# Contracting a pair of 77-key heads as 128 rows plus a stacked remainder

### Which function is being tuned?

```python
xs = layernorm(state, ln_gamma, ln_beta)      # state: (32, 512, 512)
xc = layernorm(context, ln_gamma, ln_beta)    # context: (32, 77, 512)
q = split_heads(xs @ Wq + bq)                 # 16 heads of 64
k = split_heads(xc @ Wk + bk)
v = split_heads(xc @ Wv + bv)
scores = jnp.einsum('bhqd,bhkd->bhqk', q, k) * scale
attn = jax.nn.softmax(scores, axis=-1)
o = jnp.einsum('bhqk,bhkd->bhqd', attn, v)
out = o.transpose(0, 2, 1, 3).reshape(B, S, 1024) @ Wo + bo + state
```

### What does the change do?

The two heads' 77 keys are laid out as one row of 154. The first 128 of them (77 of head A, 51 of head B) are transposed as one block and contracted against one value tile of 128 rows, in which the rows of A fill the columns of A and the rows of B those of B. The last 32 columns (26 new keys of head B and 6 that are already counted, whose value rows are zero) are transposed as a second block. That block stands three times in a tile of 96 rows (high, high, low part of the probabilities) against the high, low and high part of the values, so that one matmul makes the three passes. A batch's values come in with five transfers instead of one. ScalarE writes the remainder's high part twice; VectorE casts the remaining values once a batch and subtracts for their low part.

```diff
-        v_in = sb(st, "v_in", [KEYS, PAIRS, 2, DH])
-        v_s = sb(st, "v_s", [KEYS, 2, PAIRS, PV], F32R)
-        prob = sb(st, "prob", [P, 2, QT, 2, KEYS])
-        pT_s = sb(st, "pT_s", [KEYS, 2, 2, 2, S], F32R)
+        v_in = sb(st, "v_in", [P, PAIRS, P])
+        v_s = sb(st, "v_s", [P, 2, PAIRS, P], F32R)
+        vr_in = sb(st, "vr_in", [3 * REST, PAIRS, DH])
+        vr_s = sb(st, "vr_s", [3 * REST, PAIRS, P], F32R)
+        prob = sb(st, "prob", [P, 2, QT, W2])
+        pT_s = sb(st, "pT_s", [P, 2, 2, S], F32R)
+        pR_s = sb(st, "pR_s", [3 * REST, 2, S], F32R)
...
             def load_v(key):
-                sp.dma_start(v_in[:, :, :, :], v_dram[bass.ds(key, KEYS), :].rearrange("k (m a d) -> k m a d", m=PAIRS, a=2)).then_inc(v_loaded, 16)
+                a_rows = v_dram[bass.ds(key, KEYS), :].rearrange("k (m a d) -> k m a d", m=PAIRS, a=2)[:, :, 0, :]
+                b_rows = v_dram[bass.ds(key, HEAD_B), :].rearrange("k (m a d) -> k m a d", m=PAIRS, a=2)[:, :, 1, :]
+                sp.dma_start(v_in[0:KEYS, :, 0:DH], a_rows).then_inc(v_loaded, 16)
+                sp.dma_start(v_in[KEYS:P, :, DH:P], b_rows).then_inc(v_loaded, 16)
+
+            def load_v_rest(key):
+                rest_rows = v_dram[bass.ds(key, REST - ALSO), :].rearrange("k (m a d) -> k m a d", m=PAIRS, a=2)[:, :, 1, :]
+                for i in range(3):
+                    sp.dma_start(vr_in[REST * i + ALSO:REST * (i + 1), :, :], rest_rows).then_inc(v_loaded, 16)
...
             def values_high(b, first):
 
-                dve.wait_ge(v_loaded, 16 * (b + 1))
+                dve.wait_ge(v_loaded, 80 * (b + 1))
                 if not first:
                     dve.wait_ge(o_ready, PAIRS * b)
-                nc.vector.tensor_copy(v_halves[0], v_in[:, :, :, :]).then_inc(vb_rounded, 1)
+                nc.vector.tensor_copy(v_s[:, 0], v_in[:, :, :]).then_inc(vb_rounded, 1)
+                nc.vector.tensor_copy(vr_s[:, :, DH:P], vr_in[:, :, :]).then_inc(vr_rounded, 1)
+                dve.wait_ge(vr_rounded, b + 1)
+                nc.vector.tensor_tensor(vr_s[REST:2 * REST, :, DH:P], vr_in[REST:2 * REST, :, :],
+                                        vr_s[REST:2 * REST, :, DH:P].bitcast(F32), ALU.subtract).then_inc(vr_split, 1)
...
             def probs_low(b, p):
-                for a in range(2):
-                    dve.wait_ge(pT_hi, 2 * (PAIRS * b + p) + a + 1)
-                    nc.vector.tensor_tensor(pT_s[:, p % 2, a, 1, :], ps_pT[a][0:KEYS, :],
-                                            pT_s[:, p % 2, a, 0, :].bitcast(F32), ALU.subtract).then_inc(pT_lo, 1)
+                dve.wait_ge(pT_hi, 2 * (PAIRS * b + p) + 1)
+                nc.vector.tensor_tensor(pT_s[:, p % 2, 1, :], ps_pT[0][:, :],
+                                        pT_s[:, p % 2, 0, :].bitcast(F32), ALU.subtract).then_inc(pT_lo, 1)
+                dve.wait_ge(pT_hi, 2 * (PAIRS * b + p) + 2)
+                nc.vector.tensor_tensor(pR_s[2 * REST:3 * REST, p % 2, :], ps_pT[1][0:REST, :],
+                                        pR_s[0:REST, p % 2, :].bitcast(F32), ALU.subtract).then_inc(pT_lo, 1)
...
             def probs_high(b, p, first):
                 j = PAIRS * b + p
-                for a in range(2):
-                    act.wait_ge(probs_transposed, 2 * j + a + 1)
-                    if not (first and p < 2):
-                        act.wait_ge(o_ready, j - 1)
-                    nc.scalar.activation(pT_s[:, p % 2, a, 0, :], ps_pT[a][0:KEYS, :], ACT.Copy).then_inc(pT_hi, 1)
+                act.wait_ge(probs_transposed, 2 * j + 1)
+                if not (first and p < 2):
+                    act.wait_ge(o_ready, j - 1)
+                nc.scalar.activation(pT_s[:, p % 2, 0, :], ps_pT[0][:, :], ACT.Copy).then_inc(pT_hi, 1)
+                act.wait_ge(probs_transposed, 2 * j + 2)
+                nc.scalar.activation(pR_s[REST:2 * REST, p % 2, :], ps_pT[1][0:REST, :], ACT.Copy)
+                nc.scalar.activation(pR_s[0:REST, p % 2, :], ps_pT[1][0:REST, :], ACT.Copy).then_inc(pT_hi, 1)
...
-                mm = nc.tensor.transpose(ps_pT[a][0:KEYS, t * P:(t + 1) * P], prob[:, p % 2, t, a, :], ident[:, :])
+                rows, keys = (P, slice(0, P)) if a == 0 else (REST, slice(W2 - REST, W2))
+                mm = nc.tensor.transpose(ps_pT[a][0:rows, t * P:(t + 1) * P], prob[:, p % 2, t, keys], ident[:, :])
...
-                for a in range(2):
-                    pe.wait_ge(pT_lo, 2 * j + a + 1)
-                    cols = slice(a * DH, a * DH + P)
-                    mm = three_passes(nc, ps_o[p % 2][:, :], (v_s[:, 0, p, cols], v_s[:, 1, p, cols]),
-                                      (pT_s[:, p % 2, a, 0, :], pT_s[:, p % 2, a, 1, :]), a == 0, a == 1)
-                mm.then_inc(o_ready, 1)
+                    pe.wait_ge(vr_split, b + 1)
+                pe.wait_ge(pT_lo, 2 * j + 1)
+                three_passes(nc, ps_o[p % 2][:, :], (v_s[:, 0, p, :], v_s[:, 1, p, :]),
+                             (pT_s[:, p % 2, 0, :], pT_s[:, p % 2, 1, :]), True, False)
+                pe.wait_ge(pT_lo, 2 * j + 2)
+                nc.tensor.matmul(ps_o[p % 2][:, :], vr_s[:, p, :], pR_s[:, p % 2, :], start=False, stop=True).then_inc(o_ready, 1)
```

More of the change, by code:

```diff
@@ L572, in attend @@
     KEYS_EARLY = 2
-    PV = 3 * DH
+    REST = 32
+    ALSO = REST - (W2 - P)
+    HEAD_B = P - KEYS
     with ExitStack() as st:
@@ L588, in attend @@
         recip = sb(st, "recip", [P, 2, QT, 2])
-        v_halves = [v_s[:, i].rearrange("k m (a d) -> k m a d", a=3)[:, :, 0:3:2, :] for i in range(2)]
         ps_proj = [banks[0], banks[1]]
@@ L604, in attend @@
         vb_split = sem("vb_split")
+        vr_rounded = sem("vr_rounded")
+        vr_split = sem("vr_split")
         q_hi = sem("q_hi")
@@ L649, in batch @@
                     next_row, next_key = offset(sp, b * S + S), offset(sp, b * KEYS + KEYS)
+                    next_rest = offset(sp, b * KEYS + (KEYS + HEAD_B))
                 if not first:
@@ L657, in batch @@
                     if first:
+                        sp.wait_ge(values_zeroed, 3)
                         load_v(0)
+                        load_v_rest(HEAD_B)
                         sp.dma_start(bo_b[:, :], bo.rearrange("(a n) -> a n", a=1).to_broadcast([P, D])).then_inc(bo_loaded, 16)
@@ L664, in batch @@
                     load_v(next_key)
+                    sp.wait_ge(vr_split, b + 1)
+                    load_v_rest(next_rest)
                 if not first:
@@ L685, in values_low @@
                 pool.wait_ge(vb_rounded, b + 1)
-                pool.tensor_tensor(v_halves[1], v_in[:, :, :, :], v_halves[0].bitcast(F32), ALU.subtract).then_inc(vb_split, 1)
+                pool.tensor_tensor(v_s[:, 1], v_in[:, :, :], v_s[:, 0].bitcast(F32), ALU.subtract).then_inc(vb_split, 1)
             def divide(b, p):
                 for h in range(2):
-                    pr = prob[:, p % 2, 2 * h:2 * h + 2].rearrange("p t a k -> p (t a) k")
+                    pr = prob[:, p % 2, 2 * h:2 * h + 2].rearrange("p t (a k) -> p (t a) k", a=2)
                     rc = recip[:, p % 2, 2 * h:2 * h + 2].rearrange("p t a -> p (t a)")
@@ L696, in _ @@
             pool.memset(k_s[:, :, :, :].bitcast(F32), 0.0).then_inc(keys_zeroed, 1)
-            pool.memset(v_s[:, :, :, :].bitcast(F32), 0.0).then_inc(values_zeroed, 1)
+            pool.memset(v_in[:, :, :], 0.0).then_inc(values_zeroed, 1)
+            pool.memset(vr_in[:, :, :], 0.0).then_inc(values_zeroed, 1)
+            pool.memset(vr_s[:, :, :].bitcast(F32), 0.0).then_inc(values_zeroed, 1)
             pool.wait_ge(bo_loaded, 16)
-            pool.wait_ge(values_zeroed, 1)
             def batch(b, first, last):
@@ L827, in batch @@
                     if p == 2 and first:
-                        dve.wait_ge(values_zeroed, 1)
+                        dve.wait_ge(values_zeroed, 3)
                         values_high(b, first)
@@ L895, in exponentials @@
                         t, a = 2 * h + n // 2, n % 2
-                        last = nc.scalar.activation(prob[:, p % 2, t, a, :], ps_s[h][:, n * KEYS:(n + 1) * KEYS], ACT.Exp,
+                        last = nc.scalar.activation(prob[:, p % 2, t, a * KEYS:(a + 1) * KEYS], ps_s[h][:, n * KEYS:(n + 1) * KEYS], ACT.Exp,
                                                     bias=neg_max[:, p % 2, t, a:a + 1],
```

### What does the profiler show before the change?

The page is one execution under the profiler, slowest core; times in us unless marked ns, Lnnn a source line. Parts: engine busy times, 40 slices in busy tenths (PEclk is TensorE's granted clock), DMA queues, the critical chain, the costliest instruction groups (busy, mean ns, idle before and its releaser), DMA issues.

```text
span 2645.4 us, 45678 instructions
## 1 busy us (share of the span) xinstructions
PE 2595.3 (98%) x14352; PEld 2181.8 (82%) x14352; DVE 1695.9 (64%) x3368; ACT 1274.4 (48%) x5247; POOL 805.8 (30%) x824
## 2 busy tenths in 40 slices
PE   7999899999999999999999999999999999999999
PEld 5887788888888888888888888888888888888887
DVE  6323766666766666666676666666676666666654
ACT  3221544444555444444555544444455544444454
POOL 2000332333332333233332333233333233333332
PEclk9999999999999999999999999999999999999999
DMA  6332211111111111111111111111111111111101
GB/s 223 119 124 88 67 49 50 57 57 50 45 41 51 57 57 41 57 57 57 37 49 44 57 57 43 55 57 57 44 46 44 52 57 57 41 57 57 57 13 37
DMA packets 103546, 156.61 MB, mean 59 GB/s; under 512 B 38848, under 2 KB 38848, under 8 KB 103520
## 3 DMA queue, kind: packets, MB, share of 16 engines
q1 hardware_dynamic: 94880, 135.30, 15.9%
q10 hardware_dynamic: 8640, 20.98, 2.0%
HBM read 101.72 MB, written 54.53 MB: 59 GB/s over the span
## 4 chain that ended last, share of the span: by engine, by line
PE 74%; DVE 11%; issue 3%; ACT 2%; DVEq 0%; POOL 0%; ACTq 0%; POOLq 0%
PE bank L38 19%; PE bank L40 18%; PE bank L39 18%; PE bank L991 10%; PE bank L1004 8%; DVE x_stats L128 3%; DVE k_s L759 3%; PE bank L953 2%; ACT prob L896 1%; DVE q_s L769 1%; DVE k_s L763 1%; DVE pT_s L788 1%; DVE o_s L793 1%; DVE o_out L802 1%; ACT pT_s L907 1%
## 5 line engine op out<-in xcount | busy, mean ns | idle before, releaser
L694 POOL TENSOR_TENSOR prob<-prob,recip 128x308 f32<-128x308 f32 x512 | 358.1, 702 | 1444.3 <-DVE recip L783 1439.2
L896 ACT ACTIVATE prob<-bank,neg_max 128x77 f32<-128x77 f32 x2048 | 633.7, 334 | 170.0 <-DVE neg_max L776 170.0
L884 ACT ACTIVATE q_s<-bank,bq_c 128x512 fp32r<-128x512 f32 x256 | 176.0, 688 | 960.8 <-PE bank L40 935.5
L991 PEld LDWEIGHTS bank<-k_s,q_s 128*128 128x128 f32 x3072 | 513.2, 191 | 27.1 <-DVE q_s L769 4.4
L991 PE MATMUL bank<-k_s,q_s 128*128 128x154 f32 x3072 | 506.1, 298 | 3.8 <-DVE q_s L769 3.6
L896 ACT ACTIVATION_READ_ACCUMULATOR prob<-bank,neg_max 128x1 f32 x2048 | 438.1, 214 | 0.0
L38 PE MATMUL bank<-wo_s,o_s 128*128 128x512 f32 x1024 | 410.6, 401 | 16.9 <-DVE o_out L802 16.9
L776 DVE TENSOR_REDUCE neg_max<-bank 128x4 f32<-128x308 f32 x512 | 243.9, 477 | 273.2 <-PE bank L991 271.6
L38 PE MATMUL bank<-x_s,wq_s 128*128 128x512 f32 x1024 | 411.9, 402 | 3.1 <-POOL x_s L167 2.7
L39 PE MATMUL bank<-x_s,wq_s 128*128 128x512 f32 x1024 | 406.2, 397 | 0.0
L40 PE MATMUL bank<-x_s,wq_s 128*128 128x512 f32 x1024 | 406.0, 397 | 0.0
(11 more groups left out here) (89 smaller groups left out, 3724.2 us busy)
## 6 DMA issues: line engine op xcount, KB each, us to landing
x_in<-in_x SPq DMA_DIRECT2D x32, 1024.0 KB, 5.4
x_bo<-in_x SPq DMA_DIRECT2D x32, 1024.0 KB, 5.7
out<-o_out SPq DMA_DIRECT2D x128, 256.0 KB, 2.0
v_scratch<-v_st ACTq DMA_DIRECT2D x20, 512.0 KB, 3.6
k_scratch<-k_st ACTq DMA_DIRECT2D x40, 256.0 KB, 2.0
k_in<-k_scratch SPq DMA_DIRECT2D x32, 308.0 KB, 3.1
v_in<-v_scratch SPq DMA_DIRECT2D x32, 308.0 KB
c_n<-in_ctx SPq DMA_DIRECT2D x20, 256.0 KB, 3.1
```

Of the source, the lines that this page charges most:

```text
L694: pool.tensor_tensor(pr, pr, rc[:, :, None].to_broadcast([P, 4, KEYS]), ALU.mult).then_inc(probs_ready, 1)
L884: nc.scalar.activation(q_s[:, p % 2, 0, :], ps_proj[Q_BANK[p]][:, :], ACT.Identity, bias=bq_c[:, p:p + 1]).then_inc(q_hi, 1)
L896: last = nc.scalar.activation(prob[:, p % 2, t, a, :], ps_s[h][:, n * KEYS:(n + 1) * KEYS], ACT.Exp, bias=neg_max[:, p % 2, t, a:a + 1], a ...
L991: mm = nc.tensor.matmul(ps_s[h][:, (t % 2) * W2:(t % 2 + 1) * W2], q_s[:, p % 2, q_part, t * P:(t + 1) * P], k_s[:, k_part, p, :], start=w ...
```

### How long did it take before?

| | before |
|---|---|
| three runs, us | 2644.74, 2648.66, 2648.7 |
| median, us | 2648.66 |
| span of the profiled execution, us | 2645.4 |
| PE busy | 2595.3 us, 98% |
| PEld busy | 2181.8 us, 82% |
| DVE busy | 1695.9 us, 64% |
| ACT busy | 1274.4 us, 48% |
| POOL busy | 805.8 us, 30% |
| granted TensorE clock, mean | 0.997 |
| chain that ended last | PE 74%, DVE 11%, issue 3%, ACT 2% |

### What was expected?

TensorE was taken to set the pace: 118 us saved on matmuls less 71 us added in 31 batches, net 47, gives about 2600 us from 2648.66. The prediction was 2594 us, range 2562 to 2622.

### What happened to the run time?

Slower: a run takes 9.1% more time than it did.

| | before | after |
|---|---|---|
| median of four runs, us | 2647.3 | 2888.69 |
| lowest to highest, us | 2644.74 to 2648.7 | 2888.39 to 2890.25 |
| ratio, 95% interval | 1 | 1.0913 (1.0898 to 1.0929) |
| span of the profiled execution, us | 2645.4 | 2886.6 |
| matmuls | 14352 | 13840 |

A forecast was written before the change was run, and what follows sets the result against it.

The forecast's parts named there:

- 2.3 us a batch: Work added ahead of the first residual addition in each batch's third stage, paid in full: 71 us in 31 batches.
- Two matmuls saved in each pair: Weighing the values on TensorE: four 512-column matmuls a pair instead of six, 0.23 us each, 118 us over 256 pairs.
- nearly every stage begins as the last one's matmuls end: TensorE sets the pace, busy in 98% of the span at full clock; the same cadence was expected after the change.
- The subtraction of the remaining values: VectorE, once a batch ahead of the first residual addition: 0.8 us with its wait.
- the cast: VectorE's 512-element cast of the remaining values, once a batch: 0.43 us undisturbed, taken as 1.0 us.
- The third copy on ScalarE: 512 columns a pair, about 0.61 us, 156 us in all, mostly hidden; 0.5 us a batch charged before the residual addition.
- The strongest way to a slower kernel: Inserted work and wide value cast stretched 2.5 times: 4.5 us a batch, 140 us, about 2670 us; slower by over 0.2%: 0.04.
- the two casts: In the slower case, VectorE's cast of the remaining values takes 1.1 us and the widened 1024-element value cast 1.0 more.

### Why was the prediction wrong?

**What decided the outcome.** The prediction charged 2.3 us a batch, all of it ahead of the first residual addition. The batch grew by 7.95 us (73.97 to 81.92), in two places. In both, VectorE came late because instructions of its own were held up beside GpSimd's: the new subtraction of the remaining values, and two casts in the rounding of the next batch's inputs. TensorE then waited, its idle time growing from 50 to 231 us, and behind the waits its clock ran at half speed. With GpSimd made to wait for all four casts of that rounding, and the new subtraction given to GpSimd instead of VectorE, the kernel took 2668.5 us instead of 2888.7: these two placements account for 220 of the 241 us of loss.

**Two matmuls saved in each pair: right, but not realised in every stage.** The prediction took 0.23 us for a matmul and 118 us in all. In the four stages that TensorE fills, 0.41 of 0.47 us a stage came off, and 0.39 in one more. The other three grew, by 10.0 us together: TensorE waited 6.1 us a batch in them, for VectorE, against 0.56 us before, and part of them ran at the lower clock. The step "nearly every stage begins as the last one's matmuls end" was true of the kernel before and was carried over to the kernel after, whose other engines had been given more work.

**The subtraction of the remaining values: the largest mis-sized term.** The prediction allowed 0.8 us with its wait. It took 2.70 us in the mean, for it was put two instructions behind the cast that sets GpSimd's subtraction of the main values going. It began 0.28 us after that one and ended 0.55 us after it. It took 0.68 us in its shortest case. The prediction suspected such a stretch, but at the cast, which took 0.42 us instead of the 1.0 it was given. So the delay ahead of the first residual addition was taken as 2.3 us, and TensorE's wait there grew by 3.5 (0.56 to 4.04 us). Moving this one subtraction to GpSimd, with the casts already in order, brought 2786.2 down to 2668.5 us; the 0.68 us a batch of its shortest case are part of that. The Trainium skill, SBUF — State Buffer, section "Who interferes with whom", says that a VectorE instruction with two SBUF inputs contends with a GpSimd instruction that reads SBUF, and that one with at most one such input, outside the two-port modes, does not. The trace agrees: the subtraction was held up. The statistics ran beside this GpSimd instruction in the kernel before and behind its end after, and took 2.46 and 2.47 us.

**The clock: missing from the sum.** The prediction treated a wait as costing its own length. Behind the wait of 4.04 us the granted clock was at its lower level (0.50) for some 6 us, and matmuls started 0.43 us apart instead of 0.23. With 14 matmuls added in that wait, whose product nobody reads, the clock stayed up, and the kernel took 2812.5 us instead of 2888.7. The halved clock in this one place thus costs about 76 us; what it costs in the other place, behind the rounding of the next inputs, was not measured by itself. An estimate from the mean clocks: 2 x (1 - 0.944) x 2886.6 = 323 us were run at the lower level, against 2 x (1 - 0.997) x 2645.4 = 16 us before.

**The rounding of the next batch's inputs: not in the prediction at all.** The change doesn't touch it, yet its four casts took 3.62 us instead of 1.42, because GpSimd's subtractions, the first of which had taken 2.67 us beside the undisturbed casts, now took 1.39 us and went ahead of the third and fourth cast. With GpSimd made to wait for all four, the kernel took 2786.2 us instead of 2888.7, and the stage behind the rounding 5.69 us instead of 8.71. That stage gives 94 of the 102 us; a clock that recovered sooner behind the wait before the third output tile gives 38, and two other stages took some of it back.

**The third copy on ScalarE: hidden by the busy share, not by the order.** The prediction reasoned that an engine that is 48% busy mostly hides 0.61 us more, and charged 0.5 us once a batch, about 16 us. ScalarE's three copies, VectorE's subtraction, its next maximum and ScalarE's next exponentials follow each other in a loop, and with the copy this loop takes 6.11 us, without it 5.63. The stages that TensorE fills now last 6.13 us, so with the copy the loop has nothing left to catch up with. The prediction charged the copy where it matters least: ahead of the residual addition, leaving it out shortened TensorE's wait by only 0.27 us. Taking the copy out brought 95 us in the changed kernel, where part of it was clock, and 62 us with the two placements corrected (2668.5 to 2606.5 us). So the copy is the second cause, not the first: with the copy alone left out the kernel still took 2794.1 us, 148 us more than before the change.

**The other side of the forecast.** The strongest way to a slower kernel was put at 2670 us, by 4.5 us more on VectorE a batch. Its mechanism, VectorE's insertions stretched ahead of the residual addition, was the right one there, but only the subtraction was stretched, and beyond the 1.8 us it was given; the two casts took 0.42 and 0.69 us. It lacked the clock and the rounding of the next batch's inputs.

With both placements corrected and the copy left out, 2606.5 us remain. The gap of that kernel to the saving of the matmuls alone was not taken apart further; TensorE's waits for GpSimd in the projection (24.9 us in all) and for the residual additions (36.1 us) are among it. Nor was it shown why the order of the two engines in the rounding turned.

### What carries over to other kernels?

A saving on the engine that sets the pace is worth its length only in stages where that engine still ends last afterwards; so work through each stage's loop on the other engines with the added instructions in place, rather than their busy shares. Ahead of an instruction that the pacing engine waits for, look at what GpSimd does at that moment: here a subtraction with two SBUF inputs took 2.77 us instead of 0.68. And count a long wait on TensorE twice, once as a wait and once as the half-speed stretch that may stand behind it: here the wait of 4.04 us was followed by a stretch that cost another 2.8 us.

### What did the runs show of the hardware?

Which of VectorE and GpSimd gave way turned with the same code. In the kernel before, GpSimd's first subtraction began 0.49 us after the first of four casts and took 2.67 us, while the casts kept their 0.42 us each; after the change it began 0.51 us after it and took 1.39 us, and the third and fourth cast took 1.50 and 1.51 us. Both positions repeated in nearly every batch of their kernel. The same page of the Trainium skill, in the same section, says that the order of issue decides which of the two blocks; in both kernels GpSimd began between the starts of the second and the third cast, so that order alone does not tell these cases apart.

Adding matmuls made a kernel faster: 434 of them, in a wait, took 76 us off. The stretches of the trace show only the two levels of the granted clock, 0.50 and 1.00, and values between them where a stretch holds a change. The Trainium skill, TensorE: Matmul & The Clock Gate, section "What's actually happening", names the same two levels, 1.2 and 2.4 GHz, and starts of matmuls 0.43 us apart instead of 0.23 agree with it.
